# The attention output is added by VectorE alone, without ScalarE's copy and GpSimd's add, and the late q and k projections move in TensorE's order

## The chip, the cores and the metric

The kernel runs on one core of a Trainium2 chip. The metric is the device time of one execution in microseconds (us), the median of several. TensorE multiplies matrices and writes PSUM; VectorE (DVE in the profile), ScalarE (ACT) and GpSimd (POOL) work element by element; SyncE (SP) issues DMAs. Each engine takes its own instructions strictly in the order in which they are written, and waits for the others at semaphores.

## The reference

A chain of four blocks on a state of 16 sequences x 256 tokens x 128 channels, with a layer norm after each: an attention, a mixture of experts, another attention, and a network of six layers. The change is in the six layers alone. One layer is

```python
qkv = x @ Wqkv                          # 128 -> 3 x 1024: 16 heads of 64
q, k = l2norm(q) * qs, l2norm(k) * ksc  # then rotated by position
out = local_attention(q, k, v)          # windows of 32 tokens, each sees itself and the one before
x = x + out @ Wo                        # the addition that the change moves
a, gate = split(layernorm(x) @ W1 + b1)
x = x + (a * gelu(gate)) @ W2 + b2      # all of it in float32
```

Half of the channels of x are read from the token before ("shifted"). The kernel keeps x as `XS`: channels on partitions, tokens along the row, with channels 64 to 127 stored one column further right, so that one slice of columns gives a token's first half and the shifted second half.

## The kernel before, in words

The function `l1_network` holds the six layers. A layer has 32 visits: sequence b from 0 to 15, and of it the half j (0 or 1) of 128 tokens; six layers make 192 visits. All engines walk through the same visits, each with its own list of work (`visit` in each engine's block), and the lists are a hand-made software pipeline. In visit (b, j) TensorE works at five stages at once:

- `weigh`: the weighted sum of v for the half before (`earlier`), 256 small matmuls into `pW`.
- `project(0)` to `project(3)`: the four 512-column chunks of k and q of a half two visits ahead (`ahead`; chunks 0 and 1 are k, 2 and 3 are q). They share two PSUM banks, chunk c in bank c % 2. ScalarE squares each chunk (`square`), VectorE multiplies it with the rotary tables (`rotate`), GpSimd adds the two products (`add`). VectorE sums the squares, two chunks at a time (`sum_squares`).
- `project_v`: two chunks of v of the next sequence.
- `masks` and `scores` of this half; VectorE takes the maxima off (`maxima`), ScalarE exponentiates (`exps`), TensorE turns the weights (`turn_weights`), ScalarE copies them (`copy_weights`), VectorE sums them (`sum_exps`).
- for the half before: `turn_output` (its normed output `On` turned by TensorE into a PSUM bank, two parts), `copy_output` by ScalarE into `OT`, then `output` (eight matmuls with `Wo`, after a wait for both copies: `after(pe, s_OT, 2 * g + 2)`).
- `turn(0)` to `turn(3)`: the normed q and k (`nq`) of a half that was projected two visits before, turned by TensorE, after GpSimd's `norm` of the same chunk.

The result of `output` is in a PSUM bank. ScalarE's `copy_y` copies it to `ysb` in two instructions (L2398, L2399), the upper 64 partitions one column to the right, and GpSimd's `add_attention` (L2054) adds `ysb` to `XS`. GpSimd's order in a visit is: in visits with j = 1 first `inverse_norms` (13 small dependent steps, that need all four squares' sums of the sequence, the last of them from the visit just before), then four `norm`, `add_attention`, four `add`. The eight or nine other PSUM uses of a visit (v, turned output, output, turned q and k, one of the feed-forward) rotate over the banks 2 and 3; a planner (`plan`) gives each use its bank and the use that has to be gone from it (`freed`).

The feed-forward part of a pair of sequences is spread over four visits, which gives four kinds of visit. This text calls them by what TensorE does for the feed-forward in them: **out** (b even, j = 0: `hidden` chunk 2 after `weigh`, `ff_out` after `turn_weights`; VectorE `add_ff`), **stats** (b even, j = 1: `ff_turn`; VectorE `stats`), **norm** (b odd, j = 0: `ff_turn_normed`; VectorE `make_shift`) and **hidden** (b odd, j = 1: `hidden` chunks 0 and 1; VectorE `gated`). In the last layer nothing is left to project in the visits (14, 1), (15, 0) and (15, 1): there `project` does nothing.

TensorE's order in a visit of before, with `back` true for every visit but the first:

```python
weigh; [hidden 2]; project(0); project(1); project_v x2; masks; scores
turn_output x2; project(2); output; turn(0); turn_weights; [feed-forward]
turn(1); project(3); turn(2); turn(3); [hidden 1]
```

Of the kernel before, what the change touches and what calls it, by code (L numbers as in the profile page):

```python
# [1666 lines left out]
def l1_network(nc, env, weights, consts):  # L1667
# [25 lines left out]
    def earlier(b, j):  # L1693

        return (b, 0) if j else (b - 1, 1)
# [47 lines left out]
    with ExitStack() as ctx:  # L1743
# [52 lines left out]
        mv = sb("mv", [P, TG, 2])  # L1796
        rstd = sb("rstd", [P, TG])
        shift = sb("shift", [P, TG])
        ysb = sb("ysb", [P, P + 1])

        pp = ps("pp", [P, 4, 512])
        pS = ps("pS", [P, 2, 512])
# [36 lines left out]
        s_OTp = sem("output_turned")  # L1839
        s_OT = sem("outT_copied")  # L1840
        s_y = sem("y_made")
        s_yc = sem("y_copied")
        s_x = sem("attention_added")
        f_T2 = sem("ff_x_turned")
        f_raw = sem("ff_x_copied")
# [146 lines left out]
        @block.gpsimd  # L1992
        def _(pool):
            for s in sems:
                pool.sem_inc(s, START)
            nc.gpsimd.memset(XS[64:P, :, 0:1], 0.0).then_inc(s_clear, 1)
            pool.wait_ge(s_clear, 1)
            nc.gpsimd.memset(Vx[:, :, 0, :], 0.0).then_inc(s_clear, 1)
            pool.wait_ge(s_clear, 2)
            nc.gpsimd.memset(ysb[:, :], 0.0).then_inc(s_clear, 1)  # L2000
            pool.wait_ge(s_clear, 3)
            nc.gpsimd.memset(XS[0:64, :, T:T + 1], 0.0).then_inc(s_clear, 1)
            pool.wait_ge(s_clear, 4)

            def add(tile, j, c):
                t, half = chunk(c)
                k = 4 * tile + c
                d = pre[:, j, t, 512 * half:512 * half + 512].rearrange("p (h e d) -> p h e d", e=2, d=32)
                s = [tt[:, c, m, :].rearrange("p (h e d) -> p h e d", e=2, d=32) for m in range(2)]
                after(pool, s_kn, 4 * tile - 4)  # L2010
                after(pool, s_t, k + 1)
                nc.gpsimd.tensor_tensor(d, s[0], s[1][:, :, ::-1, :], ALU.add).then_inc(s_add, 1)  # L2012

            def inverse_norms(M, u):

                x = ss[:, u, :, :, :].rearrange("p j t h -> p (j t h)")
                y = rn[:, :, :, :].rearrange("p j t h -> p (j t h)")
                steps = Steps(pool, s_nd, NORM_STEPS)
                steps.start(M)

                def link(ins):
                    steps.inc(ins)
                    after(pool, s_nd, steps.base + steps.count)
                    held(pool, s_held)

                after(pool, s_ss, 4 * M + 4)
                after(pool, s_kn, 8 * M)
                held(pool, s_held)
                link(nc.gpsimd.tensor_scalar(x, x, 1e-24, None, ALU.max))
                link(nc.gpsimd.tensor_scalar(y.bitcast(I32), x.bitcast(I32), -0.5, RSQRT_GUESS, ALU.mult, ALU.add))  # L2030
                for it in range(3):
                    link(nc.gpsimd.tensor_tensor(nt[:, :], x, y, ALU.mult))
                    link(nc.gpsimd.tensor_tensor(nt[:, :], nt[:, :], y, ALU.mult))
                    link(nc.gpsimd.tensor_scalar(nt[:, :], nt[:, :], -0.5, 1.5, ALU.mult, ALU.add))
                    last = nc.gpsimd.tensor_tensor(y, nt[:, :], y, ALU.mult)  # L2035
                    if it < 2:
                        link(last)
                last.then_inc(s_rn, 1)
                steps.end()
                after(pool, s_rn, M + 1)  # L2040
                held(pool, s_held)

            def norm(tile, j, r):
                t, half = chunk(r)
                after(pool, s_add, 4 * tile + r + 1)
                after(pool, s_turn, 4 * tile + r - 3)
                d = pre[:, j, t, 512 * half:512 * half + 512].rearrange("p (h d) -> p h d", d=D)
                nc.gpsimd.tensor_tensor(nq[:, r, :].rearrange("p (h d) -> p h d", d=D), d,  # L2048
                                        bcast(rn[:, j, t, 8 * half:8 * half + 8], 2, D), ALU.mult).then_inc(s_kn, 1)

            def add_attention(g, b, j):
                after(pool, s_yc, 2 * g + 2)
                x = XS[:, b, j * P:(j + 1) * P + 1]
                nc.gpsimd.tensor_tensor(x, ysb[:, :], x, ALU.add).then_inc(s_x, 1)  # L2054

            def ff_rstd(Q):
                after(pool, f_mv, Q + 1)
                nc.gpsimd.tensor_tensor(rstd[:, :], mv[:, :, 1], neghalf[:, 0:TG], ALU.pow).then_inc(f_rstd, 1)

            def opening():  # L2060
                for j in range(2):
                    for c in range(4):
                        add(j, j, c)
                inverse_norms(0, 0)
                for r in range(4):
                    norm(0, 0, r)
                for c in range(4):
                    add(2, 0, c)

            def visit(l, b, j, at, first, last):  # L2070
                N = l * NB + b
                tb, tj = turned(b, j)
                qb, qj = ahead(b, j)
                if tb < NB or not last:
                    if j == 1:
                        inverse_norms(N + 1, 1 - b % 2)
                    for r in range(4):
                        norm(2 * (l * NB + tb) + tj, tj, r)
                if not (first and (b, j) == (0, 0)):
                    eb, ej = earlier(b, j)  # L2080
                    add_attention(2 * N + j - 1, eb % NB, ej)
                if qb < NB or not last:
                    for c in range(4):
                        add(2 * (l * NB + qb) + qj, qj, c)
                if j == 1 and b % 2 == 0 and not (first and b == 0):
                    ff_rstd(l * NG + ff_pair(b, j))

            def ending(l, at):
                add_attention(2 * LAYERS * NB - 1, NB - 1, 1)
                ff_rstd(l * NG + NG - 1)  # L2090

            layers(pool, visit, opening, ending)

        @block.tensor
        def _(pe):
            def freed(l, use):
# [7 lines left out]
                elif kind == "o":  # L2104
                    after(pe, s_OT, 4 * N + 2 * j + k + 1)
                elif kind == "y":
                    after(pe, s_yc, 4 * N + 2 * j + 2)
                elif kind == "t3":
                    after(pe, f_xnT, l * NG + b + 1)
                elif kind == "out":  # L2110
# [146 lines left out]
            def visit(l, b, j, at, first, last):  # L2257
# [53 lines left out]
                if back:  # L2311
                    for f in range(2):
                        turn_output(g - 1, f, bank("o", eb, ej, f))
                project(2)
                if back:
                    if (eb, ej) == (0, 0):
                        pe.wait_ge(s_wo, 16 * (l + 1))
                    output(g - 1, ej, bank("y", eb, ej, 0))
# [11 lines left out]
                    else:  # L2330
                        ff_out(Q, bank("out", p, 0, 0))
                turn(1)
                project(3)
                turn(2)
                turn(3)
                if ff and b % 2 and j == 1:
                    hidden(Q, 1, g)

# [24 lines left out]

        @block.scalar
        def _(act):
            act.wait_ge(s_clear, 4)

            def square(tile, c):
                after(act, s_ss, 2 * tile + c // 2 - 1)
# [21 lines left out]
            def exps(g, e):  # L2391
                after(act, s_sub, 2 * g + e + 1)
                nc.scalar.activation(E[:, e, :], E[:, e, :], ACT.Exp).then_inc(s_E, 1)

            def copy_y(g, bank):
                after(act, s_x, g)
                after(act, s_y, g + 1)
                nc.scalar.copy(ysb[0:64, 0:P], pp[0:64, bank, 0:P]).then_inc(s_yc, 1)  # L2398
                nc.scalar.copy(ysb[64:P, 1:P + 1], pp[64:P, bank, 0:P]).then_inc(s_yc, 1)  # L2399

            def copy_weights(g, e):
                after(act, s_ETp, 2 * g + e + 1)
# [40 lines left out]
            def visit(l, b, j, at, first, last):  # L2443
# [23 lines left out]
                if back:  # L2467
                    for f in range(2):
                        copy_output(g - 1, ej, f, at["o", eb, ej, f][0])
                if proj:  # L2470
                    square(tile, 2)
                exps(g, 0)
                exps(g, 1)
                if back:
                    copy_y(g - 1, at["y", eb, ej, 0][0])
                copy(0)
                copy_weights(g, 0)
                copy_weights(g, 1)
# [7 lines left out]
                    copy_raw(Q)  # L2486
                copy(1)
                if proj:
                    square(tile, 3)
                copy(2)  # L2490
                copy(3)
                if ff and b % 2 and j == 1:
                    gelu(Q, 1)

            def ending(l, at):
# [2 lines left out]
                gelu(Q - 1, 2)  # L2498
                for f in range(2):
                    copy_output(g, 1, f, at["o", NB - 1, 1, f][0])  # L2500
                copy_y(g, at["y", NB - 1, 1, 0][0])
                copy_raw(Q)
                normalise(Q)
                copy_normed(Q, at["t3", NG - 1, 0, 0][0])
# [6 lines left out]
        def _(dve):  # L2511
# [48 lines left out]
            def norm_output(g, j):  # L2560
# [4 lines left out]
                for f in range(2):  # L2565
                    nc.vector.tensor_tensor(On[:, f, :].rearrange("p (c e d) -> p c e d", c=4, e=2),  # L2566
                                            pW[:, f, :].rearrange("p (c e d) -> p c e d", c=4, e=2),
                                            bcast(r[:, f, :, :], 3, D), ALU.mult).then_inc(s_On, 1)

            def stats(Q):  # L2570
                after(dve, f_raw, Q + 1)
# [48 lines left out]
            def visit(l, b, j, at, first, last):  # L2620
# [20 lines left out]
                    rotate(tile, qj, 0)  # L2641
                    rotate(tile, qj, 1)
                maxima(g, j)
                if proj:
                    rotate(tile, qj, 2)
                if proj:
                    sum_squares(l * NB + qb, qb % 2, qj, 0)
                sum_exps(g, j)
                if ff:
# [6 lines left out]
                    elif b % 2 == 0:  # L2656
                        add_ff(Q, p % NG, at["out", p, 0, 0][0])
                if proj:
                    rotate(tile, qj, 3)
                    sum_squares(l * NB + qb, qb % 2, qj, 1)  # L2660

            def ending(l, at):
# [2 lines left out]
                gated(Q - 1, 1)  # L2665
                norm_output(g, 1)
                gated(Q - 1, 2)
                add_ff(Q - 1, NG - 2, at["out", NG - 2, 0, 0][0])
                stats(Q)
                make_shift(Q)  # L2670
# [157 lines left out]
```

## Time and profile before

| what | value |
|---|---|
| median of three runs | 4480.09 us (4473.79 to 4484.05) |
| the profiled execution's own time, and its span | 4480.09 us, 4478.3 us |
| busy share of the span: TensorE, VectorE, ScalarE, GpSimd | 90%, 73%, 59%, 52% |
| first and last add of an attention output (L2054) | starts at 1114.2 and 4417.8 us |
| adds of an attention output | 192 |

The execution's own time is the span and 1.8 us around it. Busy is time in which an engine has at least one instruction at work; matmuls are pipelined, so the duration of one is longer than the distance from one to the next.

### The profile page before, as it was taken

The numbers are of one execution on the slowest core, as the hardware profiler recorded it, in microseconds if no ns is written. First come the engines' busy times: TensorE is split into PE (matmuls) and PEld (weight loads), VectorE is DVE, ScalarE is ACT, GpSimd is POOL, SyncE is SP. The second block draws the span as 40 slices with busy tenths as digits, with TensorE's granted clock in tenths as the row PEclk, the third lists the DMA queues.
The fourth block names the chain that finished last, engine by engine and source line by source line (L and its number), as shares of the span: only waits on it lengthen the run. The fifth ranks groups of instructions, "written<-read, shape, count | busy, mean of one in ns | idle before, by whom it ended". The sixth has DMA issues, their size and how long they took to land. (4 is left out here: it accounts for less than half of the span.)

```text
span 4478.3 us, 177146 instructions
## 1 busy us (share of the span) xinstructions
PE 4011.2 (90%) x69459; PEld 2729.4 (61%) x69459; DVE 3249.7 (73%) x6276; ACT 2637.2 (59%) x5642; POOL 2326.7 (52%) x3246
## 2 busy tenths in 40 slices
PE   7999459577999999999999999999999999999995
PEld 5777326564666666666666666666666666666663
DVE  4777341677887787887778777787777877878874
ACT  5787433123666666666666566666666666666662
POOL 0000000114776666766667666676666766667662
PEclk9999679798999999999999999999999999999998
DMA  1000004002222232222222222222222222222221
GB/s 43 5 5 3 1 23 101 7 0 64 66 62 57 60 79 61 64 56 67 73 61 64 56 68 72 61 64 56 65 76 61 64 56 63 77 62 62 61 60 29
DMA packets 457951, 238.85 MB, mean 53 GB/s; under 512 B 42374, under 2 KB 448340, under 8 KB 457172
## 3 DMA queue, kind: packets, MB, share of 16 engines
q1 hardware_dynamic: 457172, 228.08, 19.6%
q8 instruction: 535, 8.77, 0.8%
q14 instruction: 244, 2.00, 0.1%
HBM read 32.92 MB, written 2.10 MB: 8 GB/s over the span
## 5 line engine op out<-in xcount | busy, mean ns | idle before, releaser
L2012 POOL TENSOR_TENSOR n_pre<-n_tt 128x512 f32<-128x512 f32 x768 | 961.4, 1275 | 179.8 <-DVE n_tt L2527 178.5
L2527 DVE TENSOR_TENSOR n_tt<-n_pp,n_rot 128x1024 f32<-128x1024 f32 x768 | 920.6, 1218 | 160.6 <-ACT n_sq L2371 154.5
L2116 PE MATMUL n_pp<-n_wqkv,XS 128*128 128x512 f32 x1536 | 783.5, 612 | 15.5 <-issue 9.0
L2048 POOL TENSOR_TENSOR n_nq<-n_pre,n_rn 128x512 f32<-128x512 f32 x768 | 776.8, 1043 | 29.6 <-POOL n_rn L2035 24.4
L2371 ACT ACTIVATE n_sq<-n_pp 128x512 f32<-128x512 f32 x768 | 461.1, 600 | 537.3 <-PE n_pp L2116 536.9
L2383 ACT COPY n_qkT<-n_pp 128x512 f32<-128x512 f32 x768 | 436.4, 600 | 115.7 <-PE n_pp L2128 111.0
L2128 PEld LDWEIGHTS n_pp<-ident,n_nq 128*128 128x128 f32 x3072 | 352.3, 141 | 219.7 <-issue 179.0
L2128 PE MATMUL n_pp<-ident,n_nq 128*128 128x128 f32 x3072 | 448.7, 277 | 25.6 <-DVE XS L2601 16.7
L2536 DVE TENSOR_REDUCE n_ss<-n_sq 128x16 f32<-128x1024 f32 x384 | 463.6, 1207 | 0.0
L2140 PEld LDWEIGHTS n_pp<-n_OT,n_wo 128*128 128x128 f32 x3072 | 357.7, 191 | 154.2 <-ACT n_OT L2389 152.4
L2054 POOL TENSOR_TENSOR XS<-n_ysb,XS 128x129 f32<-128x129 f32 x192 | 83.2, 433 | 649.4 <-ACT n_ysb L2399 632.0
L2140 PE MATMUL n_pp<-n_OT,n_wo 128*128 128x128 f32 x3072 | 388.6, 279 | 6.1 <-ACT n_OT L2389 4.3
L2543 DVE TENSOR_REDUCE n_nm<-n_pS 128x8 f32<-128x512 f32 x384 | 246.8, 684 | 201.5 <-PE n_pS L2162 201.5
L2121 PE MATMUL n_pp<-n_wqkv,XS 128*128 128x512 f32 x768 | 364.3, 597 | 0.0
L2389 ACT COPY n_OT<-n_pp 128x512 f32<-128x512 f32 x384 | 206.5, 588 | 255.5 <-PE n_pp L2134 253.6
L2116 PEld LDWEIGHTS n_pp<-n_wqkv,XS 128*128 128x128 f32 x1536 | 251.6, 192 | 158.8 <-issue 117.8
L2187 PE MATMUL n_pW<-n_V,n_ET 64*32 64x64 f32 x12288 | 296.2, 225 | 48.7 <-issue 48.3
L2187 PE MATMUL n_pW<-n_Vx,n_ET 64*32 64x64 f32 x12288 | 289.8, 225 | 46.7 <-issue 46.5
L2187 PEld LDWEIGHTS n_pW<-n_Vx,n_ET 64*32 64x32 f32 x12288 | 250.0, 105 | 124.4 <-issue 124.3
L2566 DVE TENSOR_TENSOR n_On<-n_pW,n_ri 128x512 f32<-128x512 f32 x384 | 246.3, 683 | 99.9 <-PE n_pW L2187 99.0
L2162 PE MATMUL n_pS<-n_qkT 64*32 64x64 f32 (+1 forms) x24576 | 283.4, 221 | 9.0 <-issue 8.9
L2162 PEld LDWEIGHTS n_pS<-n_qkT 64*32 64x32 f32 x24576 | 277.5, 105 | 22.2 <-issue 11.7
(264 smaller groups left out, 7261.1 us busy)
## 6 DMA issues: line engine op xcount, KB each, us to landing
n_V<-n_Vn SPq DMA_DIRECT2D x768, 128.0 KB, 2.4
n_Vx<-n_Vn SPq DMA_DIRECT2D x384, 128.0 KB, 2.4
n_Vx<-n_Vn SPq DMA_DIRECT2D x576, 64.0 KB, 2.1
n_wqkv<-in_L_ffn_Wqkv SPq DMA_DIRECT2D x36, 256.0 KB, 2.9
e_w<-in_L_ffn_w SPq DMA_DIRECT2D x32, 256.0 KB, 3.0
m_Y<-e_ye SPq DMA_DIRECT2D x64, 64.0 KB, 2.1
n_wo<-in_L_ffn_Wo SPq DMA_DIRECT2D x6, 512.0 KB, 4.3
a_xs<-in_L_attn_x SPq DMA_DIRECT2D x16, 128.0 KB, 2.1
```

The costliest lines, as they stand in the source:

```text
L2012: nc.gpsimd.tensor_tensor(d, s[0], s[1][:, :, ::-1, :], ALU.add).then_inc(s_add, 1)
L2048: nc.gpsimd.tensor_tensor(nq[:, r, :].rearrange("p (h d) -> p h d", d=D), d, bcast(rn[:, j, t, 8 * half:8 * half + 8], 2, D), ALU.mult).th ...
L2116: nc.tensor.matmul(pp[:, c % 2, :], XS[:, b, j * P:(j + 1) * P], wqkv[:, t * I + 512 * half:t * I + 512 * half + 512], start=True, stop=Tr ...
L2121: nc.tensor.matmul(pp[:, bank, :], XS[:, b, j * P:(j + 1) * P], wqkv[:, 2 * I + 512 * half:2 * I + 512 * half + 512], start=True, stop=Tru ...
L2128: last = nc.tensor.transpose(pp[:, bank, g * P:(g + 1) * P], nq[:, r, g * P:(g + 1) * P], ident[:, :])
L2140: last = nc.tensor.matmul(pp[:, bank, 0:P], wo[:, k, :], OT[:, j, k % 2, k // 2, :], start=(k == 0), stop=(k == I // P - 1))
L2162: last = nc.tensor.matmul(pS[W * w:W * w + W, e, i * 2 * W + o:(i + 1) * 2 * W], qkT[r:r + D, 0, i, q:q + W], qkT[r:r + D, 1, i, lo:q + W] ...
L2187: last = nc.tensor.matmul(pW[W * w:W * w + W, f, o:o + D], ET[r:r + D, e, c, W * w:W * w + W], v[r:r + D, u, m, o:o + D], start=True, stop ...
L2371: nc.scalar.activation(sq[:, c, :], pp[:, c % 2, :], ACT.Square).then_inc(s_sq, 1)
L2383: nc.scalar.copy(qkT[:, t, 4 * half:4 * half + 4, j * P:(j + 1) * P], pp[:, bank, :].rearrange("p (g q) -> p g q", g=4)).then_inc(s_qkT, 1)
L2527: nc.vector.tensor_tensor(tt[:, c, :, :].rearrange("p s (h d) -> p s h d", d=D), bcast(pp[:, c % 2, :].rearrange("p (h d) -> p h d", d=D), ...
L2536: nc.vector.tensor_reduce(ss[:, u, j, t, :], sq[:, 2 * half:2 * half + 2, :].rearrange("p k (h d) -> p (k h) d", d=D), AX.X, ALU.add).then ...
```

## The change

What it does: the copy to `ysb`, `ysb` itself and GpSimd's add are gone. VectorE adds the result of `output` from PSUM to `XS` in two instructions of 64 partitions, after `maxima`. The PSUM bank of `output` is free when that is done (`s_x`), not when ScalarE has copied (`s_yc`). TensorE's `project(2)` moves from between `turn_output` and `output` to the place of `project(3)`, and `project(3)` from there to behind `turn(3)`. ScalarE's `square` 2 and 3 and VectorE's `rotate` 2 move behind with them. Two memsets at the start go.

```diff
 GpSimd, visit and ending
-                if not (first and (b, j) == (0, 0)):
-                    eb, ej = earlier(b, j)
-                    add_attention(2 * N + j - 1, eb % NB, ej)
 TensorE, freed
                 elif kind == "y":
-                    after(pe, s_yc, 4 * N + 2 * j + 2)
+                    after(pe, s_x, 2 * N + j + 1)
 TensorE, visit
                     for f in range(2):
                         turn_output(g - 1, f, bank("o", eb, ej, f))
-                project(2)
-                if back:
                     if (eb, ej) == (0, 0):
                         pe.wait_ge(s_wo, 16 * (l + 1))
                     output(g - 1, ej, bank("y", eb, ej, 0))
...
                 turn(1)
-                project(3)
+                project(2)
                 turn(2)
                 turn(3)
+                project(3)
                 if ff and b % 2 and j == 1:
                     hidden(Q, 1, g)
 ScalarE, visit
                     for f in range(2):
                         copy_output(g - 1, ej, f, at["o", eb, ej, f][0])
-                if proj:
-                    square(tile, 2)
                 exps(g, 0)
                 exps(g, 1)
-                if back:
-                    copy_y(g - 1, at["y", eb, ej, 0][0])
...
                 copy(1)
                 if proj:
-                    square(tile, 3)
+                    square(tile, 2)
                 copy(2)
                 copy(3)
+                if proj:
+                    square(tile, 3)
 VectorE
+            def add_attention(g, b, j, bank):
+                after(dve, s_y, g + 1)
+                low, high = XS[0:64, b, j * P:(j + 1) * P], XS[64:P, b, j * P + 1:(j + 1) * P + 1]
+                nc.vector.tensor_tensor(low, pp[0:64, bank, 0:P], low, ALU.add)
+                nc.vector.tensor_tensor(high, pp[64:P, bank, 0:P], high, ALU.add).then_inc(s_x, 1)
...
                 maxima(g, j)
-                if proj:
-                    rotate(tile, qj, 2)
+                if back:
+                    add_attention(g - 1, eb % NB, ej, at["y", eb, ej, 0][0])
                 if proj:
                     sum_squares(l * NB + qb, qb % 2, qj, 0)
                 sum_exps(g, j)
...
                 if proj:
+                    rotate(tile, qj, 2)
                     rotate(tile, qj, 3)
                     sum_squares(l * NB + qb, qb % 2, qj, 1)
```

## Rows read from the trace of the kernel before

**Rows 1.** The waits, longest first: us in total, times, longest us.

```profile
POOL XS L2054 <- ACT n_ysb L2399: 632.0, 100, 12.8
...
PE n_pW L2187 <- issue: 94.9, 61, 2.8
...
PE n_pp L2128 <- POOL n_nq L2048: 5.4, 4, 3.1
```

**Rows 2.** Timeline of TensorE, from a hidden visit to a norm visit; start us, us.

```profile
2813.20 1.02 PE L2116 MATMUL n_pp<-n_wqkv,XS 128*128 128x512 f32 x2
2814.06 1.26 PE L2128 MATMUL n_pp<-ident,n_nq 128*128 128x128 f32 x8
...
2825.31 1.09 PE L2134 MATMUL n_pp<-ident,n_On 128*128 128x128 f32 x8
...
2827.21 2.02 PE L2140 MATMUL n_pp<-n_OT,n_wo 128*128 128x128 f32 x16
...
2829.88 1.18 PE L2174 MATMUL n_pW<-ident,n_E 128*128 128x128 f32 x8 [0.21 <-ACT n_E L2393]
...
2836.39 0.25 PE L2187 MATMUL n_pW<-n_Vx,n_ET 64*32 64x64 f32 x2
...
2837.80 1.98 PE L2116 MATMUL n_pp<-n_wqkv,XS 128*128 128x512 f32 x4
...
2846.87 0.60 PE L2128 MATMUL n_pp<-ident,n_nq 128*128 128x128 f32 x4
...
2850.90 0.25 PE L2187 MATMUL n_pW<-n_Vx,n_ET 64*32 64x64 f32 x2
...
2854.37 0.24 PE L2187 MATMUL n_pW<-n_Vx,n_ET 64*32 64x64 f32 x1 [2.17 <-issue]
```

**Rows 3.** Timeline of TensorE in the last layer, from the last projection on.

```profile
4364.67 1.02 PE L2116 MATMUL n_pp<-n_wqkv,XS 128*128 128x512 f32 x2
...
4371.98 1.09 PE L2134 MATMUL n_pp<-ident,n_On 128*128 128x128 f32 x8
4373.94 2.02 PE L2140 MATMUL n_pp<-n_OT,n_wo 128*128 128x128 f32 x16 [0.87 <-ACT n_OT L2389]
4377.26 0.63 PE L2128 MATMUL n_pp<-ident,n_nq 128*128 128x128 f32 x4 [1.29 <-POOL n_nq L2048]
```

**Rows 4.** Timelines of VectorE and of GpSimd in the same stretch.

```profile
4366.49 1.22 DVE L2527 TENSOR_TENSOR n_tt<-n_pp,n_rot 128x1024 f32<-128x1024 f32 x1 [0.54 <-ACT n_sq L2371]
4367.64 1.21 DVE L2536 TENSOR_REDUCE n_ss<-n_sq 128x16 f32<-128x1024 f32 x1
...
4369.22 0.36 POOL L2029 TENSOR_SCALAR n_ss<-n_ss 128x64 f32<-128x64 f32 x1
...
4376.07 4.05 POOL L2048 TENSOR_TENSOR n_nq<-n_pre,n_rn 128x512 f32<-128x512 f32 x4 [0.24 <-POOL n_rn L2035]
```

**Rows 5.** Timeline of VectorE in an out visit, and behind `ff_turn` in a stats visit.

```profile
2829.06 1.21 DVE L2536 TENSOR_REDUCE n_ss<-n_sq 128x16 f32<-128x1024 f32 x1
...
2831.49 0.25 DVE L2558 RECIPROCAL n_ri<-n_rs 128x16 f32<-128x16 f32 x1
2833.72 1.51 DVE L2601 SCALAR_TENSOR_TENSOR XS<-n_pp,n_b,XS 64x512 f32<-64x512 f32 x2 [1.98 <-PE n_pp L2226]
...
2849.73 0.88 DVE L2574 BATCH_NORM_STATS2 n_st<-n_xn 128x6 f32<-128x128 f32 x4 [0.23 <-ACT n_xn L2409]
...
2852.02 1.21 DVE L2527 TENSOR_TENSOR n_tt<-n_pp,n_rot 128x1024 f32<-128x1024 f32 x1
```

**Rows 6.** The groups by line: the nearest in width to the new additions.

```profile
L2574 DVE BATCH_NORM_STATS2 n_st<-n_xn 128x6 f32<-128x128 f32 x192 | 41.9, 281 | 14.0 <-ACT n_xn L2409 13.9
```

**Rows 7.** Windows: length, busy of PE, PEld, DVE, ACT, POOL; granted clock, DMA share, GB/s.

```profile
1101.00:4368.00 3267.00, 3119.68 (x62154) 2084.93 (x62144) 2586.91 (x3522) 2068.30 (x3891) 2212.47 (x3055) 0.99 0.25 64
2854.40:2857.80 3.40, 3.40 (x26) 1.74 (x27) 2.05 (x4) 0.60 (x1) 3.40 (x5) 0.55 0.10 6
4371.00:4382.00 11.00, 8.33 (x241) 7.46 (x234) 5.44 (x16) 6.57 (x14) 7.63 (x17) 1.00 0.33 86
```

More of the change, by code:

```diff
@@ L1798, in l1_network @@
         shift = sb("shift", [P, TG])
-        ysb = sb("ysb", [P, P + 1])
         pp = ps("pp", [P, 4, 512])
@@ L1841, in l1_network @@
         s_y = sem("y_made")
-        s_yc = sem("y_copied")
         s_x = sem("attention_added")
@@ L1999, in _ @@
             pool.wait_ge(s_clear, 2)
[L2000 to L2003, printed above, removed]
             def add(tile, j, c):
@@ L2049, in norm @@
                                         bcast(rn[:, j, t, 8 * half:8 * half + 8], 2, D), ALU.mult).then_inc(s_kn, 1)
[L2051 to L2054, printed above, removed]
             def ff_rstd(Q):
@@ L2088, in ending @@
             def ending(l, at):
-                add_attention(2 * LAYERS * NB - 1, NB - 1, 1)
                 ff_rstd(l * NG + NG - 1)
@@ L2365, in _ @@
         def _(act):
-            act.wait_ge(s_clear, 4)
+            act.wait_ge(s_clear, 2)
             def square(tile, c):
@@ L2393, in exps @@
                 nc.scalar.activation(E[:, e, :], E[:, e, :], ACT.Exp).then_inc(s_E, 1)
[L2395 to L2399, printed above, removed]
             def copy_weights(g, e):
@@ L2500, in ending @@
                     copy_output(g, 1, f, at["o", NB - 1, 1, f][0])
-                copy_y(g, at["y", NB - 1, 1, 0][0])
                 copy_raw(Q)
@@ L2667, in ending @@
                 gated(Q - 1, 2)
+                add_attention(g, NB - 1, 1, at["y", NB - 1, 1, 0][0])
                 add_ff(Q - 1, NG - 2, at["out", NG - 2, 0, 0][0])
```

## The prediction

> **What bounds the kernel now.** I read the page first: TensorE is busy for 90% of the span, far ahead of the others. The windows say it of the six layers alone: from 1101 to 4368 us TensorE is busy for 3119.68 of 3267 us, at a granted clock of 0.99, with VectorE at 2587, ScalarE at 2068 and GpSimd at 2212 us [rows 7]. So what the change is worth is read on TensorE's queue: work taken off another engine gives nothing unless TensorE waited for it. The waits come next, and the longest in the whole kernel is GpSimd's for `ysb`, 632.0 us [rows 1]. It looks like the prize and is none: TensorE waited for GpSimd's `n_nq`, the one thing of GpSimd's that it needs in a visit, for 5.4 us in all [rows 1]. GpSimd sits at `add_attention` with nothing urgent behind. TensorE's real idle time, 3267 - 3120 = 147 us, is mostly the 94.9 us of "issue" gaps inside `weigh` [rows 1], which wait for no other engine. The third view is TensorE's timeline through one round of four visits [rows 2], and the fourth is the last layer, where three visits have no projection and so show TensorE's order without the cover that the change moves [rows 3, 4].
>
> **What is removed, and what it gives.** Two ScalarE copies (0.25 us each, half of ScalarE idle), one GpSimd add of 0.43 us and the wait before it: off TensorE's path, so 0. GpSimd's `add` 0 and 1 can start earlier, but `add` 3 still waits for `rotate` 3, the last of the visit, and that is what `inverse_norms` stands behind. The cover is TensorE's own queue.
>
> **The additions on VectorE.** No row shows the operation; its width is 128 columns. The nearest row is 281 ns for 128x128 [rows 6]. Two make 0.56 us; bounds 0.2 and 1.5 (the feed-forward addition, two instructions of 512 columns, 1.51 us [rows 5]). The Trainium skill (Perfetto Trace Analysis, Optimizing Scalar/DVE Operations) gives about 125 ns of access overhead for VectorE on PSUM; with 128 columns that would be an estimate near the same 0.28 us each, and no run here isolates it. They stand behind `maxima` and wait for `output`. Queued behind them are `sum_squares`, `sum_exps` and the feed-forward's step; who waits for those is the next visit's `norm_output` and, in an out visit, `add_ff`. `sum_squares` to the reciprocal takes from 2829.06 to 2831.74, 2.7 us [rows 5]; with 0.2 for the semaphore (the first of four `norm` ends at about 4377.1, `turn(0)` starts at 4377.26 [rows 3, 4]) and 0.56 the queue is through 3.4 us after the end of `output`. `output` starts at 2827.21 and issues for 1.9 us, to 2829.1 [rows 2], and `add_ff` starts at 2833.72 [rows 5], 4.6 us behind that. Price 0. The bank is freed 0.7 us after `output`, while its next use is 1.3 us (`turn(0)`, `turn_weights`) away. Price 0.
>
> **`project(2)` taken from between `turn_output` and `output`.** This is the first real term. `output` waits for both of ScalarE's copies of the turned output. Today the wait is covered by `project(2)`: `turn_output` starts at 2825.31, `output` at 2827.21, 1.90 us later [rows 2]. In the last layer, without a projection, it is 4371.98 to 4373.94, 1.96 us, with 0.87 us of it idle for `n_OT` [rows 3]. So `output` will start no earlier than before, and `project(2)` is paid in full where it goes. Its price is the distance of starts, 2813.20 to 2814.06, 0.86 us [rows 2]. 188 visits have both: 188 x 0.86 = 162 us. Nothing downstream gives it back, since TensorE reaches `turn(0)` at the same moment as before. Floor 0 only if a copy could be done inside `turn_output`, which the last layer excludes.
>
> **`project(3)` moved to the end of the visit.** What hangs on it is a long chain over four engines: `square` 3, `rotate` 3, `add` 3 and `sum_squares`, then in a visit with j = 1 `inverse_norms` and `norm` 0, then TensorE's `turn(0)`. The last layer shows the chain binding: the projection starts at 4364.67 and ends 0.86 later at 4365.53; rotate 4366.49, sum 4367.64, inverse norms 4369.22, `norm` 0 at 4376.07 [rows 4], `turn(0)` at 4377.26 after 1.29 us idle for `n_nq` [rows 3]. End of projection to `turn(0)`: 11.73 us. In the new order the projection ends where `weigh` begins (in an out or norm visit, the ones before j = 1). TensorE needs from the start of `weigh` to `turn(0)` 2846.87 - 2836.39 = 10.48 us [rows 2], and that stays so, the projection being replaced by the wait. So `turn(0)` waits 11.73 - 10.48 = 1.25 us, where today the projection is `turn(2)`, `turn(3)` and more ahead and it waits for nothing. In 94 visits: 117 us. Lower bound 0 (if the chain's parts overlap better), upper 2 us.
>
> **`rotate` 2 moved behind the feed-forward on VectorE.** `project(0)` and `project(1)` of the next visit write the banks that `rotate` 2 and 3 read. In a visit without a long feed-forward step `rotate` 3 ends about 2.2 us after the projection's end (4366.49 + 1.22 - 4365.53), and `project(1)` is due 1.41 (`weigh`, 2836.39 to 2837.80) + 0.86 = 2.27 us after it: a tie, price 0. In a stats visit VectorE is late. Statistics begin 2.86 us after `turn(0)` and hold VectorE 2.29 us to 2852.02 [rows 2, 5]; with `turn(0)` at 11.73 that is 16.88 us after `weigh`, then two rotations of 1.15 (starts 4366.49 and 4367.64 [rows 4]), while TensorE's visit ends at its 14.51 us (2836.39 to 2850.90 [rows 2]) + 0.86 + 1.25 = 16.6. `project(0)` then waits some 0.25 us and `project(1)` again 0.25. 47 x 0.5 = 23 us; bounds 0 and 1.2 us a visit. In an out visit ScalarE, without `square` 2, begins its exponentials earlier, and the 0.21 us wait of `turn_weights` [rows 2] goes: 46 x -0.2 = -9 us. The wait of `turn(2)` for `add_ff` stays, with a projection ahead of it as now. In a hidden visit `project(3)` has a chunk of `hidden` behind it, so nothing is late.
>
> **What is absorbed.** A gap inside `weigh` delays TensorE but not the chains, so it swallows these waits. 61 such gaps, 1.56 us on average [rows 1], are spread over all kinds of visit; half fall on j = 1 visits and save up to 1.25 each (38 us), a quarter on norm visits, 0.5 each (7 us). I take -45 us, bounds 0 and -70.
>
> **Sum.** 162 + 117 + 23 - 9 - 45 = +248 us. The profiled execution's own time is 4480.09, which is also the median of the runs, 1.8 us over its span. 4480 + 248 = 4728 us, 5.5% slower. The first term is read directly from three idle gaps of before; the others lean on it.
>
> **Clock.** After the 2.17 us gap at 2854.37 [rows 2] the granted clock was 0.55 over 3.4 us, level 1.2 GHz for most of it; with 0.87 and 1.29 us idle close together it stayed at 1.00, 2.4 GHz [rows 7]. The new waits are of the second sort, so I put 0 on it. The Trainium skill (TensorE: Matmul & The Clock Gate, HAM oscillation) says that a loop whose every pass idles long enough re-throttles in every pass; by that rule the time would be the third rival's. The last layer's row speaks against it.
>
> **Rivals.**
> - *Only the first term.* The gaps and the queues hide both chains: 4480 + 162 - 9 = 4633, say 4640. For it: the 0.86 us added in each visit also gives the chains time where they don't start at `project(3)`. Against: these start there. Chance 0.17.
> - *Mine*, all terms, 4728: 0.60. Its own range 4675 to 4790.
> - *The clock falls in each j = 1 visit*, where two waits (1.0 and 1.25 us) stand 1.9 us apart. 3.4 us at half speed cost 1.7 us; 94 x 1.7 = 160, together 4888. Against: the last layer. Chance 0.08.
> - *VectorE becomes the bound.* It is busy for 79% of the six layers [rows 7], 13.7 us of a visit of 17.3 (1114.2 to 4417.8 us for 191), and gets 0.56 more. If rotation 3 is late by 1 us in all four kinds, 188 x 1 - 23 gives 4893 at worst, 4810 if it is half. Chance 0.10.
> - *Faster: GpSimd is what sets the pace.* If `turn(r)` really waited on GpSimd, taking away its wait would pull the norms ahead by 0.43 us and one 0.16 us semaphore: 191 x 0.59 = 113 us, 4367. It decides if the timeline shows TensorE waiting for `n_nq` in most visits; it shows 5.4 us. Chance 0.03. That it does nothing (the moved projection fills as much idle time as it leaves: 147 us idle against 162) needs idle time at the new places, and there is none but the gaps: 0.02.
>
> What a measurement of this kernel can tell from no change is about 0.2%, 9 us. Faster 0.03, same 0.02, slower 0.95. The range for 8 in 10 goes from the first rival to the half-sized VectorE case: 4635 to 4810.
>
> **What would show it.** In the profile after: a wait of TensorE's L2140 line (`output`) for `n_OT` of about 0.87 to 1.0 us in every visit, 165 to 190 us in all; a wait of `turn(0)` for `n_nq` near 1.25 us in j = 1 visits, 80 us or more in all, where it was 5.4; waits of the k projections for `n_tt` near 20 us; GpSimd's wait moved to `n_pre` for `n_tt`; the two additions near 0.28 us each; the clock still 0.99. I am wrong if `output` starts less than 1.8 us after `turn_output`, or if `norm` 0 comes in time.

## The result, and the profile after

The changed kernel takes 4599.48 us (median of four runs, 4594.91 to 4605.34) against 4482.07 us for the kernel before on the same chip (4473.79 to 4490.13): ratio 1.0263, 95% interval 1.0239 to 1.0287. It is 117 us slower. The forecast was 248 us slower, with a range that began at 4635 us. The profiled execution has a span of 4603.8 us, 125.5 more than before.

The windows of the kernel after, over its six layers (columns as in [rows 7]):

```profile
1103.00:4492.00 3389.00, 3095.75 (x62321) 2086.09 (x62309) 2699.09 (x3901) 2006.39 (x3516) 2156.79 (x2872) 1.00 0.24 62
```

The six layers are 122 us longer, TensorE has 293 us of idle time in them instead of 147, and the clock reads 1.00 where it read 0.99. Who waited for whom, in us in total, times, longest; TensorE's own waits and those of the new add path:

```profile
POOL n_pre L2006 <- DVE n_tt L2502: 959.5, 373, 11.1
...
DVE XS L2548 <- PE n_pp L2125: 223.0, 192, 3.1
...
PE n_pp L2125 <- ACT n_OT L2373: 164.9, 192, 1.1
...
PE n_pp L2113 <- POOL n_nq L2042: 64.2, 68, 3.1
...
PE n_pW L2172 <- issue: 47.6, 53, 2.0
...
PE n_pp L2101 <- DVE n_tt L2502: 14.9, 29, 1.4
```

GpSimd's big wait has only changed its name, from `ysb` to `n_tt`, and grown to 959.5 us; it cost nothing before [rows 1] and costs nothing now. `output` (L2125) waits for ScalarE's copies in all 192 visits. `turn(0)` (L2113) waits for `n_nq` for 64.2 us instead of 5.4. And the gaps in `weigh` that wait for no engine ("issue") went from 94.9 us to 47.6, which the change did not aim at.

A stats visit on TensorE and GpSimd, from the last projection of the out visit ahead of it; it answers to [rows 2] and to the last layer's [rows 3, 4]:

```profile
2606.26 1.02 PE L2101 MATMUL n_pp<-n_wqkv,XS 128*128 128x512 f32 x2
2607.21 0.25 PE L2172 MATMUL n_pW<-n_Vx,n_ET 64*32 64x64 f32 x2
...
2612.48 1.46 PE L2147 MATMUL n_pS<-n_qkT 64*32 64x64 f32 x128
2613.87 1.09 PE L2119 MATMUL n_pp<-ident,n_On 128*128 128x128 f32 x8
2615.84 2.02 PE L2125 MATMUL n_pp<-n_OT,n_wo 128*128 128x128 f32 x16 [0.87 <-ACT n_OT L2373]
2618.98 0.63 PE L2113 MATMUL n_pp<-ident,n_nq 128*128 128x128 f32 x4 [1.12 <-POOL n_nq L2042]
...
2625.29 1.13 PE L2101 MATMUL n_pp<-n_wqkv,XS 128*128 128x512 f32 x2
...
2610.61 0.36 POOL L2023 TENSOR_SCALAR n_ss<-n_ss 128x64 f32<-128x64 f32 x1
...
2617.79 4.05 POOL L2042 TENSOR_TENSOR n_nq<-n_pre,n_rn 128x512 f32<-128x512 f32 x4 [0.25 <-POOL n_rn L2029]
```

`turn_output` to `output` is 1.97 us, as in the last layer of before. The projection ends at 2607.12, `weigh` begins at 2607.21, and `turn(0)` starts at 2618.98: 11.86 us after the projection's end where 11.73 were forecast, with 1.12 us idle.

The two additions by line:

```profile
L2549 DVE TENSOR_TENSOR XS<-n_pp,XS 64x128 f32<-64x128 f32 x192 | 56.7, 295 | 2.7
L2548 DVE TENSOR_TENSOR XS<-n_pp,XS 64x128 f32<-64x128 f32 x192 | 54.4, 284 | 223.0 <-PE n_pp L2125 223.0
```

284 and 295 ns, and nothing behind them is late.

### The profile page after: what moved, and what is told of

Its sections match the earlier page's. It is cut to its first block and busy times, and to the rows that moved or that the text cites. A ratio compares the mean times of both kernels' runs of the same rounds, so it can differ in the third digit from the quotient of the medians.

```text
span 4603.8 us, 176762 instructions
## 1 busy us (share of the span) xinstructions
PE 3985.8 (87%) x69459; PEld 2732.1 (59%) x69459; DVE 3360.7 (73%) x6660; ACT 2572.4 (56%) x5258; POOL 2266.0 (49%) x3052
## 3 DMA queue, kind: packets, MB, share of 16 engines
q8 instruction: 535, 8.77, 0.8%
## 5 line engine op out<-in xcount | busy, mean ns | idle before, releaser
L2006 POOL TENSOR_TENSOR n_pre<-n_tt 128x512 f32<-128x512 f32 x768 | 970.3, 1277 | 979.1 <-DVE n_tt L2502 959.5
L2101 PE MATMUL n_pp<-n_wqkv,XS 128*128 128x512 f32 x1536 | 778.2, 606 | 15.9 <-DVE n_tt L2502 14.9
L2125 PE MATMUL n_pp<-n_OT,n_wo 128*128 128x128 f32 x3072 | 389.9, 280 | 164.9 <-ACT n_OT L2373 164.9
L2113 PE MATMUL n_pp<-ident,n_nq 128*128 128x128 f32 x3072 | 444.7, 276 | 82.1 <-POOL n_nq L2042 64.2
L2113 PEld LDWEIGHTS n_pp<-ident,n_nq 128*128 128x128 f32 x3072 | 350.3, 141 | 271.8 <-issue 231.2
L2125 PEld LDWEIGHTS n_pp<-n_OT,n_wo 128*128 128x128 f32 x3072 | 359.4, 192 | 204.3 <-ACT n_OT L2373 201.8
L2361 ACT COPY n_Vn<-n_pp 128x512 f32<-128x512 f32 x384 | 225.1, 586 | 105.2 <-PE n_pp L2106 105.2
L2377 ACT ACTIVATE n_E<-n_E 128x512 f32<-128x512 f32 x384 | 232.4, 629 | 84.9 <-DVE n_E L2523 84.3
```

Source lines behind the costliest of these rows:

```text
L2101: nc.tensor.matmul(pp[:, c % 2, :], XS[:, b, j * P:(j + 1) * P], wqkv[:, t * I + 512 * half:t * I + 512 * half + 512], start=True, stop=Tr ...
L2113: last = nc.tensor.transpose(pp[:, bank, g * P:(g + 1) * P], nq[:, r, g * P:(g + 1) * P], ident[:, :])
L2125: last = nc.tensor.matmul(pp[:, bank, 0:P], wo[:, k, :], OT[:, j, k % 2, k // 2, :], start=(k == 0), stop=(k == I // P - 1))
```

## The experiments

All ran beside the kernel before on the same chip; ratios are to it, with 95% intervals. Not all experiments ran on one chip, so they are compared by their ratios. "Gaps" are TensorE's waits inside `weigh` that wait for no engine ("issue"), in the profiled execution. Four theories on these gaps were put to the test: A, a long matmul right ahead of `weigh` shrinks them; B, only new idle time does; C, any time added does; D, they depend on how long before `weigh` the last wait ahead of it is satisfied.

| run | edit | ratio (interval) | median us | gaps us |
|---|---|---|---|---|
| changed kernel | | 1.0263 (1.0239 to 1.0287) | 4599.48 | 47.6 |
| e1 | addition alone | 0.9988 (0.9976 to 1.0000) | 4470.40 | 92.3 |
| e2 | order alone | 1.0277 (1.0261 to 1.0293) | 4601.12 | 45.0 |
| e3 | project(3) alone last | 1.0316 (1.0299 to 1.0334) | 4621.70 | 48.9 |
| e4 | project(2) alone moved | 1.0136 (1.0116 to 1.0156) | 4541.15 | 57.0 |
| e5 | project(2) twice | 1.0261 (1.0243 to 1.0278) | 4602.58 | 95.4 |
| e6 | changed kernel, bubble filled | 1.0327 (1.0310 to 1.0344) | 4637.72 | 46.0 |
| e7 | project(0) ahead of weigh | 0.9882 (0.9863 to 0.9901) | 4436.17 | 50.7 |
| e8 | project(0), (1) ahead | 1.0211 (1.0195 to 1.0228) | 4581.72 | 45.2 |
| e9 | project(3) twice | 1.0140 (1.0117 to 1.0162) | 4543.57 | 65.1 |
| e10 | e1 and e7 | 0.9870 (0.9847 to 0.9892) | 4423.47 | 41.8 |
| e11 | e10, exps first in out visits | 0.9973 (0.9961 to 0.9986) | 4468.32 | 39.4 |
| e12 | changed kernel, one wait ahead of weigh | 1.0281 (1.0256 to 1.0305) | 4616.27 | 70.1 |
| e13 | before, one wait ahead of weigh | 1.0055 (1.0033 to 1.0076) | 4513.04 | 117.5 |

**e1, the addition alone.** The diff of the change for `add_attention`, `copy_y` and `freed`, and on VectorE:

```diff
                 if proj:
                     rotate(tile, qj, 2)
+                if back:
+                    add_attention(g - 1, eb % NB, ej, at["y", eb, ej, 0][0])
```

> Kernel of before with the addition on VectorE alone (behind maxima and rotate 2); TensorE's order untouched. If the copy and the GpSimd add lay beside TensorE's path, as the prediction has it: 4480 us within 10, the 632 us wait of GpSimd gone without a gain. If GpSimd's wait set the pace: about 4367 us. If VectorE's two instructions (0.3 us each) reach TensorE: up to 188 x 0.56 = 105 us more.

0.9988: the copies, the GpSimd add and a 632 us wait taken away are worth 0.1%, at the edge of what can be told. GpSimd did not set the pace.

**e2, the order alone**, with `copy_y` and the GpSimd add kept, and square 2, 3 and rotate 2 moved as in the change.

```diff
-                project(2)
...
                 turn(1)
-                project(3)
+                project(2)
                 turn(2)
                 turn(3)
+                project(3)
```

> Kernel of before with the new order of the projections alone; copy and GpSimd add kept. If the whole loss is the order: the time of the changed kernel, 4599 us within 15, with 165 us of waits of output for the copies. If the new add path costs something of its own, this is clearly faster than 4599.

1.0277, the same as the changed kernel within the intervals, with the same waits:

```profile
PE n_pp L2140 <- ACT n_OT L2388: 164.3, 192, 1.1
...
PE n_pp L2128 <- POOL n_nq L2048: 60.4, 75, 3.1
...
PE n_pW L2187 <- issue: 45.0, 54, 1.6
```

The whole loss is the order of the projections.

**e3, project(3) alone.**

```diff
                 turn(1)
-                project(3)
                 turn(2)
                 turn(3)
+                project(3)
```

> Kernel of before with project(3) alone moved behind turn(3); project(2) still covers the copies, so waits of output stay near 5 us. The chain to turn(0) is as long as in the changed kernel: 60 us of waits for n_nq. Theory A (a long matmul right ahead of weigh gives the fetch of TensorE's instructions its time): the gaps in weigh fall from 95 to about 48 us and the slow clock goes too, so 4480 + 60 - 62 = 4478 us. Theory B (the new idle time at output does it): gaps stay at 95 us and the time is 4540 us.

Neither: 1.0316, slower than both moves together. TensorE's waits show a cover that nobody had counted:

```profile
PE n_pp L2128 <- POOL n_nq L2048: 63.3, 78, 3.1
PE n_pp L2128 <- ACT n_qkT L2383: 63.0, 96, 0.9
...
PE n_pp L2128 <- DVE XS L2601: 56.2, 46, 1.2
...
PE n_pW L2187 <- issue: 48.9, 54, 1.8
...
PE n_pp L2128 <- ACT n_xnT L2420: 40.0, 47, 1.1
```

A projection between `turn(1)` and `turn(3)` covers the emptying of the bank that they share (63.0 + 56.2 + 40.0 = 159 us of waits, 18 of them there before). In the full change project(2) stands there, so it isn't seen. The gaps fell to 48.9, as A says, but the new idle time lets B stand too.

**e4, project(2) alone**, put ahead of project(3), with its square and rotation.

```diff
                     for f in range(2):
                         turn_output(g - 1, f, bank("o", eb, ej, f))
-                project(2)
...
                 turn(1)
+                project(2)
                 project(3)
                 turn(2)
                 turn(3)
```

> Kernel of before with project(2) alone moved away from between turn_output and output, to just ahead of project(3); turn(2) and turn(3) stand ahead of weigh as before. Waits of output 162 us, waits of turn(0) about 94 x 0.38 less what gaps absorb = 20 us. Theory A (long matmul ahead of weigh): gaps in weigh stay near 95 us, 4480 + 162 + 20 - 10 = 4650 us. Theory B (idle time at output): gaps fall to 48 us, clock recovers, 4590 us.

```profile
PE n_pp L2140 <- ACT n_OT L2388: 164.1, 192, 1.1
...
PE n_pW L2187 <- issue: 57.0, 50, 2.0
...
PE n_pp L2128 <- POOL n_nq L2048: 33.0, 58, 3.1
```

The wait of `output` is there in full (164.1), the one of `turn(0)` at half size (33.0), since the projection ends earlier. The gaps are 57.0 with `turn(2)` and `turn(3)` ahead of `weigh`: against A. Part of the low time is the 16.7 us wait for `XS` that two projections cover.

**e5, project(2) twice**, 0.86 us of busy work added where the cover is.

```diff
+                        if c == 2:
+                            nc.tensor.matmul(pp[:, c % 2, :], ...)
                         project_qk(tile, qb % NB, qj, c)
```

> Kernel of before with the matmul of project(2) issued twice (the second writes the same values again): 0.86 us of busy work more per visit, no new idle time, nothing moved; it covers the copies as before. Theory A (a long matmul right ahead of weigh shrinks the gaps) and theory B (only idle time does): gaps in weigh stay near 95 us, 4475 + 162 = 4637 us. Theory C (any time added to a visit, busy or idle, gives the fetch its time): gaps fall to about 50 us and the slow clock goes, 4475 + 162 - 62 = 4575 us.

```profile
PE n_pW L2187 <- issue: 95.4, 65, 2.4
...
PE n_pW L2174 <- ACT n_E L2399: 21.9, 47, 0.9
```

Gaps 95.4: time added in the middle of a visit does nothing to them, so C is out. The time rose by 117 and not 162 us. From the start of `turn_output` to that of `output` a visit takes 2.65 us on average, where it took 1.93 to 2.02 (by kind of visit): 0.64 to 0.72 us more for 0.86 us of work, so `output` used to start 0.14 to 0.23 us late behind project(2), and that slack is used up. `turn(0)` also follows `output` about 0.1 us sooner; that this is slack of the same sort is not shown.

**e6, the bubble of the changed kernel filled** with a matmul whose result `output` overwrites.

```diff
+                    y = bank("y", eb, ej, 0)
+                    if proj and (qb, qj) != (NB, 0):
+                        nc.tensor.matmul(pp[:, y, :], ...)
-                    output(g - 1, ej, bank("y", eb, ej, 0))
+                    output(g - 1, ej, y)
```

> Changed kernel with one useless 512-column matmul ahead of output, into the bank that output then overwrites, in nearly every visit: the wait for the copies is filled with 0.86 us of busy work, so its idle time falls from 165 to near 5 us and the time of a visit stays. Theory A and C: gaps in weigh stay near 48 us, time within 10 us of the changed kernel. Theory B: gaps return to about 95 us with the slow clock, 4599 + 60 = 4660 us.

```profile
PE n_pp L2304 <- ACT n_OT L2379: 49.1, 178, 0.4
...
PE n_pp L2113 <- POOL n_nq L2042: 47.0, 70, 3.1
PE n_pW L2172 <- issue: 46.0, 46, 2.3
```

Most of the idle time is gone, 164.9 us of it down to 49.1, and 7.8 at `output` itself (the filler, L2304, waits for the first copy to leave the bank, which pushes `output` back and makes the kernel about 0.6% slower than the changed one, 1.0327 for 1.0263), and the gaps stay at 46.0. Idle time at `output` is not what shrinks them. `turn(0)` still has its new 47.0 us, so B is out only with e7, where the gaps shrink with no idle time added.

**e7, project(0) ahead of weigh**, in the kernel before.

```diff
+                project(0)
                 if back:
                     ...
                     weigh(eb % 2, ej)
                 if ff and b % 2 == 0 and j == 0:
                     hidden(Q, 2, g - 1)
-                project(0)
                 project(1)
```

> Kernel of before with project(0) ahead of weigh and nothing else moved: no time added, a 0.86 us matmul right ahead of weigh. Theory A: gaps in weigh fall to about 48 us, 4475 - 60 = 4415 us. Theories B and C: gaps stay at 95 us, 4475 us within 10. If norm_output, which now comes 0.86 us later on VectorE, pushes the maxima back, a few us more.

0.9882, faster than before by 1.2%, from one line moved:

```profile
PE n_pW L2187 <- issue: 50.7, 53, 2.1
...
PE n_pS L2162 <- issue: 19.7, 27, 2.1
```

50.7 us in `weigh`, with no time added anywhere: against B and C. `scores` has 19.7 (8.9 before), so a part of the gaps only moved on.

**e8, project(1) too.**

```diff
+                project(0)
+                project(1)
                 if back:
                     ...
                     weigh(eb % 2, ej)
```

> As the one before with project(0) and project(1) both ahead of weigh. Theory A: gaps at or under 48 us; but project(1) needs rotate 3 of the visit before, 2.4 us after its projection, and norm_output comes 1.7 us later on VectorE, so some of it is given back: 4400 to 4450 us. Theories B and C: 4475 to 4520 us, gaps near 95 us.

```profile
PE n_pp L2116 <- DVE n_tt L2527: 76.2, 101, 1.7
...
PE n_pS L2162 <- issue: 56.2, 68, 2.2
...
PE n_pW L2187 <- issue: 45.2, 37, 1.7
```

Worse than either forecast: VectorE's `norm_output` waits for `weigh` and stands ahead of the rotations, so the projections wait 76.2 us for their banks, and the gaps are in `scores` instead (56.2).

**e9, project(3) twice** at its old place, between `turn(1)` and `turn(2)`.

```diff
+                        if c == 3:
+                            nc.tensor.matmul(pp[:, c % 2, :], ...)
                         project_qk(tile, qb % NB, qj, c)
```

> Kernel of before with the matmul of project(3) issued twice at its old place, ahead of turn(2) and turn(3): 0.86 us of busy work more per visit, between turn(1) and turn(3), the last instruction ahead of weigh that waits for another engine. Theory A (only a long matmul right ahead of weigh helps): gaps in weigh stay near 95 us and 4480 + 162 = 4642 us, as project(2) issued twice did but for its own small gains. Theory D (the fetch gains when the last waits ahead of weigh are satisfied earlier): gaps fall to about 55 us, as with project(2) moved there, and 4580 us.

```profile
PE n_pW L2187 <- issue: 65.1, 57, 2.1
...
PE n_pp L2128 <- POOL n_nq L2048: 9.6, 18, 3.1
```

65.1: nearer to D's 55 than to A's 95, though nothing long stands right ahead of `weigh`. With 162 us of work added, the kernel is 61 us slower.

**e10, the addition of e1 and the move of e7 together.**

```diff
+                project(0)
                 if back:
...
+                if back:
+                    add_attention(g - 1, eb % NB, ej, at["y", eb, ej, 0][0])
```

> Kernel of before with the addition on VectorE and project(0) ahead of weigh. If the two add up: 0.9988 x 0.988 = 0.987 of before, 4420 us. If VectorE, now with 0.56 us more and norm_output later, is late with the rotations: up to 40 us more.

0.9870, as the product says: the fastest kernel here, 4423 us, 3.8% under the changed one.

**e11, ScalarE's exponentials ahead of square 2** in out visits, on top of e10.

```diff
-                if proj:
+                late = ff and b % 2 == 0 and j == 0
+                if proj and not late:
                     square(tile, 2)
                 exps(g, 0)
                 exps(g, 1)
+                if proj and late:
+                    square(tile, 2)
```

> As the one before, and in out visits ScalarE's exponentials go ahead of square 2, as the changed kernel has them in all visits. turn_weights waited 0.5 us for them in these 46 visits: 4420 - 23 = 4397 us. Rival: square 2 now ends 1.5 us later, rotate 2 and all behind it on VectorE shift, and TensorE waits for the feed-forward addition instead: 4420 us or more.

```profile
PE n_pp L2211 <- DVE XS L2553: 59.8, 46, 1.4
...
PE n_pW L2172 <- issue: 39.4, 48, 1.4
```

The rival was right: `rotate` 2 is late, `add_attention` behind it too, and now `ff_out` waits 59.8 us for the bank that the addition holds. This is the one price of freeing the bank by `s_x`; the changed kernel, with `rotate` 2 elsewhere, doesn't pay it.

**e12 and e13, a wait and nothing else.** Ahead of `weigh`, in the changed kernel for square 2, in the kernel before for square 3 of the visit before:

```diff
                     weights_ready(l * NG + eb // 2, g - 1, eb % 2, ej)
+                    if not (last and b == NB - 1):
+                        after(pe, s_sq, 4 * (g + 2) + 3)      # + 4 in the kernel before
                     weigh(eb % 2, ej)
```

> Changed kernel with one more wait ahead of weigh: for ScalarE's square 2 of the visit before, which ends about 0.9 us before weigh begins, so that the wait itself costs no idle time. Theory A (a long matmul right ahead of weigh): nothing changes, gaps in weigh near 48 us, 4600 us. Theory D (the gaps depend on how long before weigh the last wait is satisfied, since TensorE's queue can only run ahead from there): gaps rise towards 90 us, 4640 to 4660 us.

> Kernel of before with one more wait ahead of weigh, for ScalarE's square 3 of the visit before, which ends 0.1 us or more before weigh begins (in a hidden visit long before): nearly no idle time of its own. Theory A: gaps near 95 us, 4480 to 4490 us. Theory D: gaps well over 95 us, 120 to 160, and 4510 to 4560 us.

```profile
PE n_pW L2172 <- issue: 70.1, 56, 2.7
```

and of e13:

```profile
PE n_pW L2187 <- issue: 117.5, 70, 3.9
```

No wait of TensorE for a square shows in either. The gaps rose all the same, from 47.6 to 70.1 and from 94.9 to 117.5, and the times with them (against the kernel before, 1.0281 for 1.0263, whose intervals overlap, and 1.0055, which is clear). By A nothing would have happened. The rise is smaller than D was given (near 90, and 120 to 160).

## Why the prediction missed, point by point

- **The removed copy, add and wait: 0.** Right. e1 gives 0.1% for it.
- **The additions: 2 x 0.28 us, hidden.** Right: 284 and 295 ns.
- **project(2) no longer covers the copies: +162 us.** Right. The wait of `output` went from 4.3 to 164.9 us, +161, and e4 has the same by itself.
- **The chain from project(3) to turn(0): +117, less 38 absorbed.** The mechanism was right, the wait 1.12 us where 1.25 was forecast. Of the 94 visits some 65 wait, 64.2 - 5.4 = +59 us in all instead of +79: the gaps absorbed more than their share. Each visit with j = 1 that doesn't wait has a gap of 0.68 us or more ahead of `turn(0)`, and each without a gap waits.
- **rotate 2 behind the statistics: +23, less 7.** Waits of projections for `n_tt` rose from 5.7 to 14.9, +9.
- **The exponentials in out visits: -9 us.** Mis-sized. I took one gap of 0.21 us [rows 2]; the wait has two parts, one for each half of the weights. From `turn(0)` to `ff_out` TensorE's timeline of before and then of after has

```profile
2829.07 0.60 PE L2128 MATMUL n_pp<-ident,n_nq 128*128 128x128 f32 x4
...
2830.90 1.49 PE L2226 MATMUL n_pp<-n_hT,n_w 128*128 128x512 f32 x3
```

```profile
2889.03 0.60 PE L2113 MATMUL n_pp<-ident,n_nq 128*128 128x128 f32 x4
2889.46 1.04 PE L2159 MATMUL n_pW<-ident,n_E 128*128 128x128 f32 x8
2890.34 2.74 PE L2211 MATMUL n_pp<-n_hT,n_w 128*128 128x512 f32 x6
```

From `turn(0)` to `ff_out` it is 1.83 against 1.31 us in this pair of visits, and 1.85 against 1.31 on average over the 46 out visits: 0.52 x 46 = -24 us. Less than half of the 0.52 us is marked as idle in the timeline.

- **The gaps in TensorE's stream: taken as given.** This is the step that failed. I counted them as a cover that swallows new waits ("What is absorbed") and kept their sum, without a reason. Waits for "issue" on TensorE's lines of the six layers went from 94.9 + 9.0 + 8.9 + 3.3 = 116 us to 47.6 + 3.8 = 51 us, -65.
- **The clock: 0.** The rival of a falling clock was wrong in the sign. The records of the granted clock have ten stretches of 3.4 us at 1.2 GHz in the six layers of before, all at gaps of 1.76 to 2.22 us (there are 24 gaps of 1.75 us or more), and one in those of after, behind gaps of 0.72 and 1.25 us. At half speed each costs up to 1.7 us: -15 us. With 0.87 and 1.12 us of idle time in a visit the clock did not fall, and it read 1.00 for 0.99 as the longer gaps went. The Trainium skill (TensorE: Matmul & The Clock Gate, HAM oscillation) ties the fall to idle time in each pass; the two new waits, which come together in every second visit, did not do it.

Sum: 161 + 59 + 9 - 24 - 65 - 15 = +125 us, against 125.5 in the spans (the medians differ by 117). Of the 123 us between forecast and measurement, 80 are the gaps and the clock behind them, 20 the chain, 15 the exponentials, 7 the rotations.

**Why the gaps shrank.** `weigh` is 64 matmuls in the program, which the trace records as 128 matmuls and 128 weight loads (the 256 of its description counts both): 256 instructions in 1.4 us. Only `scores` is as dense, from 2612.48 to 2613.87 in the rows of after. The profile's page lists the engines' code as DMA traffic of its own:

```profile
q8 instruction: 535, 8.77, 0.8%
```

8.77 MB in 535 transfers is 16.4 KB each. The Trainium skill (Advanced Engine Details and Errata, ISA Cache) has lines of 16 KB or 256 instructions: by that, an estimate, one `weigh` uses up one of them.

The trace of before shows the gaps to be waits for such a transfer. It has 72 gaps of over 0.5 us that wait for no engine, in `weigh` and elsewhere in the six layers. Counted in TensorE's records (matmuls, weight loads and those of its queue), they stand whole multiples of 256 apart, to within one record in 65 of 71 cases and to within six in the others. And each ends 1.2 to 1.7 us after a transfer of q8 has landed, 2.2 to 2.9 us after that transfer's start. The gap that ends at 2854.37 [rows 2] comes behind one that ran from 2852.07 to 2853.05; of the DMA traffic from 2851.90 to 2853.10 this line is it:

```profile
q8 instruction: 1, 0.02, 5.1%
```

So each `weigh` has one place where a block of code ends and the next one begins. Where it lies past the 160th of the 256 instructions (68 of the 192 visits before, 76 after) most visits have a gap, 55 before and 47 after; of the others 3 have, in either kernel. No run has fewer than 68 or more than 78 such late places, so it is not that the new order, or instructions added in an experiment, moved them out of the way. What fell is the mean gap of the late visits that have one, from 1.54 to 0.87 us, and the transfer starts earlier against `weigh`. Medians over the late visits with a gap:

| run | the transfer's start, from the start of `weigh` | gaps in `weigh`, us in all |
|---|---|---|
| e13 | 0.65 us after | 117.5 |
| e1 | 0.40 after | 92.3 |
| before | 0.34 after | 94.9 |
| e5 | 0.30 after | 95.4 |
| e12 | 0.11 after | 70.1 |
| e8 | 0.10 after | 45.2 |
| e4 | 0.08 ahead | 57.0 |
| e6 | 0.19 ahead | 46.0 |
| e9 | 0.21 ahead | 65.1 |
| e11 | 0.32 ahead | 39.4 |
| changed kernel | 0.34 ahead | 47.6 |
| e7 | 0.35 ahead | 50.7 |
| e3 | 0.36 ahead | 48.9 |
| e10 | 0.36 ahead | 41.8 |
| e2 | 0.43 ahead | 45.0 |

The later the start, the larger the gaps, by and large; e8, where only 37 late visits have a gap, is the exception. What moves the start is read from the experiments: not idle time (e6, e7), not time added in the middle of a visit (e5), not only what stands directly ahead of `weigh` (e4, e9), but also a wait with no length of its own (e12, e13, which put it 0.45 and 0.31 us later). A projection of 0.86 us between the waits of `turn(3)` and `weigh` pushes `weigh` back and the transfer much less: 0.68 us of the 0.86 are won in the changed kernel, 0.69 in e7. That fits D: TensorE's queue looks ahead, and asks for the next block, only from the last wait that is satisfied. Which instruction asks for a block is not shown, and D as it was written down has the sign of all of these runs and misses the size of three (e9, e12, e13).

## What to carry to other kernels

An instruction between a producer and its consumer on the busiest queue is often a cover: before moving it, read what the next instruction waits for, best at a place where the cover happens to be absent, and then follow what hangs on the moved one over all engines. Gaps that wait for no engine are not a constant of the kernel: here they were waits for the next 16 KB of TensorE's code, they grew when a wait was added ahead of dense code, and one long matmul with its waits already met, put ahead of such code, gained 1.2%. The longest wait in the table may be worth nothing.

## What the runs showed of the hardware

TensorE stopped at places a multiple of 256 instructions apart, for up to 2.8 us, and went on 1.2 to 1.7 us after a 16 KB transfer of code had landed (before). A wait that costs no idle time of its own made these gaps 22 to 23 us longer in all (e12, e13). Ten of the 24 gaps of 1.75 us or more in before came with 3.4 us at 1.2 GHz, while two idle stretches of 0.87 and 1.12 us, 2 us apart, in every second visit of after did not. Two VectorE additions of 64 x 128 from PSUM take 284 and 295 ns.
